# Weight passes, tiles of w_down and the rows of ones moved in the fill of a one-core attention and feed-forward kernel

### What does this kernel compute?

```python
def fp4_linear(x, w):
    xq = fp4_quant_dequant(x)     # per 16: scale = max|x|/6, nearest grid value, times scale
    wq = fp4_quant_dequant(w)
    return jnp.einsum('bsk,nk->bsn', xq, wq)

x = x + tanh(g_xattn[0]) * xattn(layernorm(x), ctx, ctx, W_q, b_q, ..., W_o, b_o)
y = layernorm(x)
h = silu(fp4_linear(y, w_gate)) * fp4_linear(y, w_up)
x = x + tanh(g_ffn[0]) * fp4_linear(h, w_down)
```

### What was edited?

1. The ones rows of `ks` are no longer filled by one VectorE instruction over the three buffers. GpSimd fills those of buffer 0, and two DMAs in the SyncE queue, behind the loads of the feed-forward weights, copy them to buffers 1 and 2. TensorE waits for both copies at the place where it waited for the fill.
2. Passes 0 and 1 keep their iterations, but stand behind `aggregate` of that iteration instead of ahead of it.
3. Pass 2 stands in iteration 5 instead of 4, and the tiles of w_down in iteration 6 instead of 5, on all three engines. In their iteration they keep their place, behind the row maxima of the group four back: group 1 for the pass, group 2 for the tiles.

```diff
@@ sync
+            sp.wait_ge(setup_fill, 2)
+            ones = slice(SCORE_ROWS, SCORE_ROWS + MAX_ROWS)
+            for e in range(1, OPS_BUFS):
+                sp.dma_start(ks[ones, e], ks[ones, 0]).then_inc(ones_copied, 16)
@@ gpsimd
             nc.gpsimd.memset(va[:], 0.0).then_inc(setup_fill, 1)
             pool.wait_ge(setup_fill, 1)
+            nc.gpsimd.memset(ks[SCORE_ROWS:SCORE_ROWS + MAX_ROWS, 0], 1.0).then_inc(setup_fill, 1)
+            pool.wait_ge(setup_fill, 2)
             nc.gpsimd.memset(va[:, :, :, :, 16:17], 1.0).then_inc(setup_fill, 1)
@@ scalar
-                if it == 5:
+                if it == 6:
                     weights_high(GATE_UP_TILES, TILES)
@@ vector
-            nc.vector.memset(ks[SCORE_ROWS:SCORE_ROWS + MAX_ROWS], 1.0).then_inc(ones_ready, 1)
             weights_low(0, ATTENTION_TILES)
...
                     low_part(xnT, XNT, xnT_hi, xnT_lo, g)
-                if it == 2:
-                    quantise_weights(0)
-                if it == 3:
-                    quantise_weights(1)
                 if (g := group(it, 8)) is not None:
                     quantise_h(g, 8)
                 if (g := group(it, 8)) is not None:
                     quantise_h(g, 9)
                 if (g := group(it, 6)) is not None:
                     quantise_x(g, 0)
                 if (g := group(it, 1)) is not None:
                     aggregate(stats, mv, ln1, ln1_scale, g)
                 if (g := group(it, 4)) is not None:
                     row_max(g, 2)
+                if it == 2:
+                    quantise_weights(0)
+                if it == 3:
+                    quantise_weights(1)
...
                     row_max(g, 3)
-                if it == 4:
+                if it == 5:
                     quantise_weights(2)
-                if it == 5:
+                if it == 6:
                     weights_low(GATE_UP_TILES, TILES)
@@ tensor
                     if n == GATE_UP_TILES:
-                        pe.wait_ge(max_ready, 8)
+                        pe.wait_ge(max_ready, 12)
...
             weights_T(0, ATTENTION_TILES)
-            pe.wait_ge(setup_fill, 2)
-            pe.wait_ge(ones_ready, 1)
+            pe.wait_ge(setup_fill, 3)
+            pe.wait_ge(ones_copied, 16 * (OPS_BUFS - 1))
             pe.wait_ge(bias_v, 2)
...
-                if it == 5:
+                if it == 6:
                     weights_T(GATE_UP_TILES, TILES)
```

More of the change, by code:

```diff
@@ L144, in flamingo_block @@
         setup_fill = sem("setup_fill")
-        ones_ready = sem("ones_ready")
+        ones_copied = sem("ones_copied")
         setup_act = sem("setup_act")
```

### Where does the old version spend its time?

One profiled execution on the slowest core, in us unless ns is written; L12 is line 12 of the kernel. 1 busy time (PEld: TensorE's weight loads), 2 busy tenths in 40 slices (PEclk: granted clock), 3 DMA queues, 4 the chain that ended last, 5 costly groups with the idle time before them and its releaser, 6 DMA issues.

```text
span 1897.2 us, 50313 instructions
## 1 busy us (share of the span) xinstructions
PE 1812.6 (96%) x18232; PEld 1636.2 (86%) x18232; DVE 1750.0 (92%) x2863; ACT 1370.1 (72%) x3349; POOL 1289.7 (68%) x1740
## 2 busy tenths in 40 slices
PE   4589999999999999999999999999999999999986
PEld 3478998999999899999999999989999998999875
DVE  6659999999999999999999999999999999999996
ACT  3378778777777877777787777778777777877652
POOL 2347777777777777777777777777777777776641
PEclk8799999999999999999999999999999999999998
DMA  4755665565566556556655665665565566555300
GB/s 131 146 117 119 131 132 124 120 135 124 115 132 134 122 120 136 125 114 131 132 124 119 131 129 114 132 134 122 120 135 124 115 131 132 124 119 119 65 25 17
DMA packets 206470, 226.32 MB, mean 119 GB/s; under 512 B 27280, under 2 KB 193680, under 8 KB 193936
## 3 DMA queue, kind: packets, MB, share of 16 engines
q1 hardware_dynamic: 199696, 221.53, 55.1%
q10 hardware_dynamic: 6528, 1.57, 0.4%
HBM read 154.34 MB, written 67.11 MB: 117 GB/s over the span
## 4 chain that ended last, share of the span: by engine, by line
PE 91%; DVE 5%; ACT 2%; issue 1%; POOL 1%; ACTq 0%; POOLq 0%; DVEq 0%
PE ring L953 56%; PE pv_bank L1045 7%; PE s_bank L1057 6%; PE st_bank L1029 6%; PE ring L984 6%; PE ring L1077 5%; PE ring L1012 3%; PE ring L1002 2%; DVE ks L775 1%; DVE mneg L826 0%; PE pv_bank L1019 0%; DVE h L745 0%; DVE qh_v L748 0%; DVE qh_amax L739 0%; ACT pr L643 0%
## 5 line engine op out<-in xcount | busy, mean ns | idle before, releaser
L953 PE MATMUL ring<-wguT,xqT 128*128 128x512 f32 (+1 forms) x2304 | 582.4, 388 | 1.9 <-DVE uy L810 1.8
L643 ACT ACTIVATE pr<-st_bank 128x512 f32<-128x512 f32 x512 | 310.7, 607 | 219.7 <-PE st_bank L1029 211.2
L953 PEld LDWEIGHTS ring<-wguT,xqT 128*128 128x128 f32 x2304 | 399.6, 189 | 50.7 <-DVE uy L810 2.7
L826 DVE TENSOR_REDUCE mneg<-s_bank 128x8 f32<-128x1024 f32 x256 | 309.6, 1209 | 60.4 <-PE s_bank L1057 60.4
L493 POOL TENSOR_TENSOR h<-uy 128x512 f32<-128x512 f32 x128 | 247.7, 1935 | 43.6 <-DVE uy L805 37.2
L953 PE MATMUL ring<-wdT,hqT 128*128 128x256 f32 x1920 | 253.5, 284 | 0.0
L953 PEld LDWEIGHTS ring<-wdT,hqT 128*128 128x128 f32 x1920 | 241.6, 191 | 0.0
L497 POOL TENSOR_TENSOR h<-uy 128x192 f32<-128x192 f32 x128 | 114.1, 891 | 164.3 <-DVE uy L810 164.3
L1029 PE MATMUL st_bank<-qs,ks 99*128 99x128 bf16 x2048 | 201.4, 220 | 7.4 <-ACT pr L643 6.6
L1057 PE MATMUL s_bank<-ks,qs 96*128 96x128 bf16 x2048 | 159.6, 221 | 12.8 <-DVE mneg L826 11.5
L1057 PEld LDWEIGHTS s_bank<-ks,qs 96*128 96x128 bf16 x2048 | 124.4, 98 | 36.9 <-issue 22.1
(11 more groups left out here) (148 smaller groups left out, 4589.4 us busy)
## 6 DMA issues: line engine op xcount, KB each, us to landing
ks<-k_scr SPq DMA_DIRECT2D x384, 128.0 KB, 7.4
q_scr<-qparts SPq DMA_DIRECT2D x384, 64.0 KB
k_scr<-kparts SPq DMA_DIRECT2D x384, 64.0 KB
qs<-q_scr SPq DMA_DIRECT2D x64, 384.0 KB, 5.2
x_in<-in_x_dram SPq DMA_DIRECT2D x64, 256.0 KB, 8.7
c_in<-in_ctx_dram SPq DMA_DIRECT2D x64, 256.0 KB, 3.3
qs<-q_scr SPq DMA_DIRECT2D x64, 256.0 KB, 5.8
x<-in_x_dram SPq DMA_DIRECT2D x64, 256.0 KB, 2.7
```

Source lines behind the costliest of these rows:

```text
L643: nc.scalar.activation(pr[:, n % PR_BUFS], st_bank[:].rearrange("p (h t) -> p h t", h=4), ACT.Exp).then_inc(p_ready, 1)
L826: dve.tensor_reduce(mneg[:, b, 8 * (i % 2):8 * (i % 2) + 8], s_bank[:].rearrange("p j (h t) -> p (j h) t", t=SEQ), AX.X, ALU.max, negate=T ...
L953: ins = pe.matmul(dst, lhs[a][k], rhs[b][k], start=(first and k == 0 and i == 0), stop=(k == n - 1 and i == 2))
```

### How fast was the old version?

| | |
|---|---|
| median of 3 runs | 1901.46 us (1899.79 to 1905.72) |
| profiled execution | 1899.06 us, span 1897.2 us, mean granted clock 0.984 |
| busy in the span | PE 96%, VectorE (DVE) 92%, ScalarE (ACT) 72%, GpSimd (POOL) 68% |
| PE busy from 24.3 to 95.6 us | 38.9 of 71.3 us |
| PE busy from 220 to 1000 us | 780.0 of 780.0 us |

### What was expected?

TensorE was taken to bound the steady part, left unchanged, so the change acts on the fill. The terms summed as +6 - 9.5 - 9 + 5 + 4 = -3.5 us, about 1898 us, range 1889 to 1905.

### Faster or slower?

The edit cost 0.66% of the run time.

The changed kernel is slower: 1914.14 us median of 5 runs (1909.27 to 1916.43) against 1901.46 us, a ratio of 1.0066 with a 95% interval of 1.0054 to 1.0078. The profiled execution took 1912.23 us, with a span of 1910.4 us.

What follows compares the result with a forecast made beforehand.

Steps and rivals of the forecast that it cites:

- The move of the third pass and the tiles: Iterations 4 to 6: about 9 us gained, then 5 and 4 us lost, so nearly neutral.
- The copies: Setup: TensorE's first product waits for two copies queued behind the load of w_down, until near 22.8 us; 6 us lost.
- Passes 0 and 1: Iterations 2 and 3: the aggregation's chain runs beside the pass; about 5 and 4.5 us gained, together 9.5 us.
- Iteration 4: It loses the third pass, behind which TensorE waited 9.68 us for the row maximum; about 9 us gained.
- Iteration 5: It takes in the third pass, partly hidden as v's product no longer waits for the tiles; 5 us lost.
- Iteration 6: It takes in the tiles of w_down, which cost it some 4 us, as they did iteration 5.
- The way to be slower: Fill: copies land well after w_down and iteration 5 exposes the third pass in full; +9 us, 1910 us; slower 0.08.

### Why was the prediction wrong?

The forecast was 1898 us, 3.5 us faster than before; the kernel took 1914.1 us, 12.7 us slower. The main cause is the wait for the copies of the ones rows in front of TensorE's first product: with the rows filled by VectorE as before and the rest of the change kept, the kernel took 1904.1 us, and with the copies kept and only their wait put in front of the first masked score product it took 1905.0 us. So by the medians 9 to 10 of the 12.7 us are this wait. The second cause, nearly as large, is the third weight pass in iteration 5: that move alone, with the tiles, made the kernel 8.4 us slower (1910.1 us), where the tiles alone made no difference (1901.9 us). The one part that helps is the order of the first two passes, 5.1 us faster alone (1896.6 us). The parts add up within the noise: 5.1 gained and 8.4 lost give 3.3 lost, and the two together measured 2.4.

Which of the two causes is the larger is not settled. The 95% intervals of these comparisons reach 2 to 3 us to either side, and the single traces weigh them the other way: at the start of iteration 9, the kernels with the rows filled by VectorE and with the wait put back were only 3.9 and 5.1 us ahead of the changed one, and the third pass and the tiles moved alone were 10.3 us behind the kernel before.

Most of the forecast's error lies elsewhere than in the copies, whose direction it had. It put the result 16.2 us too low. The move of the third pass and the tiles was forecast as neutral and cost 8.4 us; the first two passes were forecast to gain 9.5 us and gained 5.1 us, which makes 4.4 us; the copies were forecast at 6 us and cost 9 to 10 us. So the step that failed most is the price of the third pass in iteration 5, with what it brought on in iteration 6.

- **The copies: the direction was right, the term too small.** The forecast saw that the first product would wait for two small copies behind the load of w_down, and put 6 us on it: landing at 22.0 us, product near 22.8 us. The trace has the product at 24.45 us, 7.8 us later than before, because the SyncE queue issued the load at 16.47 and not at 15.51 us (one issue ahead of it took 1.25 us instead of 0.59 us, and the queue was already 0.4 us late at the loads before it), the load took 6.8 instead of 6.5 us, and the copies landed about 1 us behind it. By the times of whole kernels the part is worth 9 to 10 us.
- **Passes 0 and 1: the total gain was too large, and iteration 3 was the step that failed.** Forecast were 5 and 4.5 us, 9.5 in all; alone, this part gained 5.1 us: 3.3 us in iteration 2, nothing in iteration 3 (26.7 against 26.3 us), and the rest in later iterations, which the forecast did not count. The forecast ran the freed chain beside the pass and kept the pass at 9.8 us. But the chain that is freed includes GpSimd's splits of queries and keys, and beside them VectorE's steps are longer: the pass took about 13 us, `qh_c` 1.36 instead of 0.53 us, `qh_v` 1.74 instead of 0.89 us. With those splits cut to one column each, both passes took 9.8 us again, iterations 2 and 3 were 5.2 and 3.1 us shorter than before, and the kernel took 1892.9 us. Part of that gain is the missing work of the splits itself. In iteration 3 the longer pass sits directly ahead of the tiles and the scores, and it used up the gain; in the changed kernel it took 26.8 us. The warning stood in the trace of before: in iteration 4, where splits overlapped the third pass, a step took 2.19 us that takes 1.63 us in passes 0 and 1, and another 1.73 instead of 0.89 us. The Trainium skill, "GPSIMD Engine Reference", section "Key points", says that GpSimd shares its SBUF interfaces with VectorE and contends with VectorE's instructions in a 2-port mode or with two SBUF inputs. By that rule the trace agrees: steps with two inputs went from 0.89 to 1.74 us, and the run without the splits gave them back. A 16-bit step with one input went from 0.53 to 1.36 us and came back too, which is by that rule if it ran in a 2-port mode; no row here shows its mode.
- **Iteration 4: right.** Forecast 9 us gained, measured 10.4 us in the changed kernel and 9.7 us with the move alone.
- **Iteration 5: the price of the pass was half of what it is.** Forecast were 5 us lost, the trace shows 10.0 us, and 9.2 us with the move alone. The argument was that the tiles, which had delayed the product behind them until 108.09 us, were gone and would hide part of the pass. They were gone, but with the tiles alone moved away the iteration took 18.3 us, and with the pass in it 33.4 us: the pass costs 15.1 us there, where it cost about 10 us in iteration 4. It holds back the second half of the attention output, for which TensorE waited 6.2 us (7.1 us in the changed kernel); the pass itself is stretched to 12.4 us; and the row maxima that come after it by DMA take 7.5 us to arrive. In iteration 4 there was no attention output yet to hold back. The wait for the row maxima is less sure. The DMA that brings them was issued by ScalarE at 110.17 us, behind SyncE's loads of `qs` and `ks`, whose issue ran from 105.99 to 110.1 us; in the trace of before it was issued at 112.82 us, ahead of those loads at 114.09 us, and TensorE did not wait for it. The order of the two was not changed by itself, so this share is read from the traces and not shown by a run. Nor is it clear that the loads lengthened the DMA: one of the same size, issued at 69.09 us in the trace of before, released TensorE 6.6 us later, at 75.72 us. The Trainium skill, "DMA: Bandwidth & Descriptors", section "Issuing engines are not separate DMA queues", says that DMAs of all issuing engines run on the same 16 DMA engines and interleave. The 7.5 us for 12 KB, against those 6.6 us, do not contradict it, and no run here tests it.
- **Iteration 6: 4 us forecast, 6.3 us in the changed kernel's trace and 9.2 us with the move alone.** In the kernel with the move alone, the tiles take TensorE the same 4 us as before (132.25 to 136.28 us against 104.07 to 108.09 us), and half a microsecond of waiting goes with them. Another 2 us lie ahead of them, from `xnT` to the scores (10.9 against 8.9 us), and 1 us in the value product behind them (2.78 against 1.68 us): TensorE ran part of that iteration at 1.2 GHz, the lower of its two levels (a granted clock of 0.70 between 119 and 136 us, with `pv_bank` products of 1.93 us where they take 1.08 us in the trace of before). It had idled for most of the stretch from 98 to 107 us, at a granted clock of 0.50; that this idling is why the clock was low later is read from the trace and not shown by a run. A last 1 us is a wait for the DMA of the row maxima at 151.4 us. With the tiles moved and the pass left in iteration 4, iteration 6 was 6.1 us longer, at a mean granted clock of 0.89; the pass in iteration 5 made it 3.1 us longer still, at 0.80.
- **The way to be slower was named, with parts of it right.** The forecast gave 1910 us if the copies landed well after w_down and the third pass was exposed in full. The second condition came true and more; the first did not need to, since the load itself was late.

What stays open is the 2.3 us at the end of the span, where the granted clock was lower in this execution, and the size of the part of the copies: 9 to 10 us by the medians, 7.8 us at the start of iteration 2, and 4 to 5 us at the start of iteration 9. The ten executions of each of the two kernels that show it spread over 8 us (1900.5 to 1908.5 and 1900.9 to 1908.9 us), and the trace is of one of them.

### What carries over to other kernels?

A wait belongs in front of the first instruction that needs the data: a constant that is first read in iteration 4 (at 75.72 us in the trace of before) was waited for in front of the first product, behind 2.1 MB of other loads in the same queue, and by the medians that one line cost more than the first two passes gained. A block of work moved later in a pipeline's fill falls into a fuller iteration; price it by what stands behind it on its engine there and who waits for that, not by the idle time of the iteration. When a reordering lets two engines work at the same time, take the durations of both from a stretch where they already overlap.

### What did the runs show of the hardware?

VectorE and GpSimd slow each other when both work on operands in SBUF: VectorE's 16-bit steps of 128x1408 went from 0.53 to 1.36 us and from 0.89 to 1.74 us, and GpSimd's split of 128x512 from 1.16 to 1.80 us. DMAs of 12 KB issued during or just behind the loads of a group's operands took 7.5 and 8.5 us to arrive. Over 9 us in which TensorE was busy for 3.2 us its mean granted clock was 0.50; it was 0.77 over the next 12 us and 0.70 over the 17 us behind those, in which TensorE was busy for 12.7 us.
